# Attention's result kept in f32 and split into f16 halves in the output stage of an attention and expert kernel

## The chip, the cores and the metric

One core of one Trainium2 chip runs the whole program. The metric is the device time of one execution in microseconds (us), the median of three runs. A core has TensorE (PE, matrix products; PEld is its weight load), VectorE (DVE), ScalarE (ACT), GpSimd (POOL) and SyncE (SP), which here only issues DMAs. Each engine has a program of its own, runs it strictly in order, and waits for the others through semaphores.

## The reference

The layer norm of `h` (4 batches of 512 tokens, 256 wide) goes into two branches, and the result is the input plus both.

```python
xn = _layernorm(x)
# attention: 16 heads, low-rank queries and keys, rotary part, causal
attn = einsum('bhqd,bhkd->bhqk', q_full, k_full) * scale
attn_weights = softmax(where(causal, attn, -inf))
out = einsum('bhqk,bhkd->bhqd', attn_weights, v).transpose(0, 2, 1, 3).reshape(B, S, H * V_HEAD)
attention = out @ w_o
# experts: 64 of them, the best 8 for each token, at most 64 tokens for each expert
scores = softmax(xf @ router_w.T); topk_w, topk_idx = top_k(scores, 8)
slot_out = (silu(xb @ w_gate) * (xb @ w_up)) @ w_down * topk_w
x = x + attention + scatter_add(slot_out)
```

## The kernel before

**Stages.** Up to about 90 us the kernel normalises the input, forms the low-rank parts, combines weights and routes the tokens. Up to about 205 us it makes the queries. Then comes attention, with the experts laced into it, and from about 529 us the output stage.

**Attention and experts.** Attention works in 128 units. A unit `g` is a batch `b`, a tile `t` of 32 queries, and one half `c` of the heads. Two units of the same tile make one value group `v` (64 of them). Four units make a pair `p`, and in each of the 32 pairs two experts are computed in four steps (`experts`). The order of tiles is the table `TORDER`: the first batch goes tile 12 to 15 first, the others go 15, 0, 14, 1 and so on, so that long and short rows take turns. For a unit PE forms scores (L1150), DVE takes the row maximum (L934), ACT the exponential (L651), DVE the reciprocal of the sum (L940), POOL scales the probabilities (L459), PE transposes them (L1180), DVE and ACT copy one half each out of PSUM (L951, L659), and PE multiplies by the values (`values`, L1191) into PSUM bank 6.

**The result of a value group.** It is 128 partitions by 256 numbers in bank 6. The last product takes f16 operands, in a high and a low half for accuracy. So ACT writes the high half, the f16 copy (`o_high`, L664), and then DVE subtracts it from the f32 value still in the bank and writes the low half (`o_low`, L957). Both go to `OUTS`, which lies over the queries that are no longer needed. PE's next `values` overwrites the bank and waits for that subtraction (L1188).

**The order of each queue** is written out by hand in the `for p in range(PAIRS)` loops of ACT (L695), DVE (L997), PE (L1248) and POOL (L494). In each pair DVE has two `o_low`: one after the copy `pt_out(g + 1)` and before the expert step, one after `pt_out(g + 2)` and before `row_max(g + 5)`. POOL's loop also gathers the rows of the next experts (`fetch`, L449) and adds the finished ones to the sums in HBM by an indirect DMA (`add_rows`, L466), each waiting for the one before.

**The output stage** has 16 blocks `j` of 128 tokens, in four slots `n`. PE makes 24 matmuls for a block (`project_out`, L1276), with `OUTS` as weights, once the DVE addition of the block four before has emptied the bank. SP waits for the last expert addition and the last value group (L391), then loads for each block the input and two rows of expert sums (`load_base`, L396 and L398) and stores the result (`store`, L402); a slot's next load is issued behind its store. POOL adds the three tiles (`base`, L510 and L512). DVE adds the product to them (`finish`, L1029). ACT has nothing to do in this stage.

The loop of DVE around the subtractions is:

```python
recip(g + 2); row_max(g + 3); pt_out(g + 1)
if p > 0:
    o_low(2 * p - 1)
experts(g)
if more:
    row_max(g + 4)
recip(g + 3); experts(g + 1); pt_out(g + 2)
o_low(2 * p)
if more:
    row_max(g + 5)
```

Of the kernel before, what the change touches and what calls it, by code (L numbers as in the profile page):

```python
# [5 lines left out]
ALU = mybir.AluOpType  # L6
ACT = mybir.ActivationFunctionType
AX = mybir.AxisListType
F32 = mybir.dt.float32
F16 = mybir.dt.float16  # L10
# [4 lines left out]
P = 128  # L15
B, S, H = 4, 512, 256
# [4 lines left out]
NB = T // P  # L21
QB = S // P
HP = NH // 2
# [19 lines left out]
QT = 32  # L43
# [5 lines left out]
UNITS = B * NT * 2  # L49
# [10 lines left out]
PAIRS = E // 2  # L60
# [25 lines left out]
def mla_moe_kernel(nc, h, w_q_a, g_q_a, w_q_b, w_kv_a, g_kv_a, w_kv_b, w_o, router_w, w_gate, w_up,  # L86
# [7 lines left out]
    with ExitStack() as ctx:  # L94
        def sb(name, shape, dt):
            return ctx.enter_context(nc.sbuf_tensor(name, shape, dt))

        def sem(name):
            return ctx.enter_context(nc.semaphore(name))
# [3 lines left out]
        qreg = sb("queries", [P, B * HP * 2 * 2 * S], F16)  # L103
        Q = qreg[:, :].rearrange("p (b t c l n) -> p b t c l n", b=B, t=NT, c=2, l=2)
        QW = qreg[:, :].rearrange("p (b t c l k m q) -> p b t c l k m q", b=B, t=NT, c=2, l=2, k=4, m=2)
        OUTS = qreg[:, :].rearrange("p (r i h l w q) -> p r i h l w q", r=B, i=QB, h=2, l=2, w=HP)
        KT = sb("keys_t", [P, 2, T], F16)
        V = sb("values", [P, NB, RK], F32)
        WVO = sb("w_values_out", [P, 2, HP, H], F16)
# [72 lines left out]
        def lot(n):  # L182
            a = work[:, at[0]:at[0] + n]
            at[0] += n
            return a
# [28 lines left out]
        for _ in range(4):  # L214
# [3 lines left out]
        at[0] = 0  # L218
        MA, MB, XR, OUT = ([lot(H) for _ in range(4)] for _ in range(4))

        nmax = small[:, 0:8].rearrange("p (g s) -> p g s", s=2)
        sums = small[:, 8:16].rearrange("p (g s) -> p g s", s=2)
        rinv = small[:, 16:24].rearrange("p (g s) -> p g s", s=2)

        bank = ctx.enter_context(nc.psum_tensor("psum", [P, 8, 512], F32))
# [24 lines left out]
        s_sc, s_max, s_exp, s_rin = (sem(n) for n in ("s_sc", "s_max", "s_exp", "s_rin"))  # L250
# [1 line left out]
        s_nrmv = sem("s_nrmv")  # L252
        s_pt = [sem(f"s_pt{s}") for s in range(2)]
        s_pte = [sem(f"s_pte{s}") for s in range(2)]
        s_pv, s_ohi, s_olo = sem("s_pv"), sem("s_ohi"), sem("s_olo")

        s_w = [sem(f"s_w{q}") for q in range(4)]
        s_xb = [sem(f"s_xb{q}") for q in range(2)]
# [1 line left out]
        s_f, s_xbt, s_eg, s_hd, s_hm, s_hmt, s_y, s_add = (  # L260
            sem(n) for n in ("s_f", "s_xbt", "s_eg", "s_hd", "s_hm", "s_hmt", "s_y", "s_add"))

        s_base, s_bl, s_fin, s_o = sem("s_base"), [sem(f"s_bl{n}") for n in range(4)], sem("s_fin"), sem("s_o")
# [4 lines left out]
        def unit(g):  # L268
            b, v, c = g // (2 * NT), g // 2 % NT, g % 2
            return b, TORDER[b][v], c  # L270
# [4 lines left out]
        def blocks(t):  # L275
            return t // 4 + 1
# [5 lines left out]
        def heads(a, n=NH):  # L282
            return a.rearrange("p (h n) -> p h n", h=n)

        def after(eng, semaphore, value):

            if not isinstance(value, int) or value > 0:
                eng.wait_ge(semaphore, value)
# [231 lines left out]
        def _(act):  # L520
# [55 lines left out]
            for hd in range(NH + 1):  # L576
# [6 lines left out]
                if hd >= 2 and hd % 2 == 0:  # L583
                    act.wait_ge(s_vo, hd)
                    n = hd // 2 - 1
# [25 lines left out]
                if hd >= 8 and hd % 8 == 0:  # L611
                    n = hd // 8 - 1
# [32 lines left out]
            def exps(g):  # L645

                _, t, _ = unit(g)
                n = blocks(t) * P
                act.wait_ge(s_max, g + 1)
                for s in range(2):  # L650
                    ins = act.activation(PR[g % 4][:, s, 0:n], bank[:, 2 * (g % 2) + s, 0:n], ACT.Exp,  # L651
                                         bias=nmax[:, g % 4, s:s + 1], accum_out=sums[:, g % 4, s:s + 1])
                ins.then_inc(s_exp, 1)

            def pt_out(g):
                _, t, c = unit(g)
                n = blocks(t) * P
                act.wait_ge(s_pt[1], g + 1)
                act.activation(PT[:, c, 1, 0:n], bank[:, 5, 0:n], ACT.Copy).then_inc(s_pte[1], 1)  # L659

            def o_high(v):
                b, t, _ = unit(2 * v)
                act.wait_ge(s_pv, v + 1)
                act.activation(OUTS[:, b // 2, t // 4, b % 2, 0, :, t % 4 * QT:(t % 4 + 1) * QT], heads(bank[:, 6, 0:2 * P], HP),  # L664
                               ACT.Copy).then_inc(s_ohi, 1)

            def experts(g):
                f = g % 4
                if f == 0:
                    act.wait_ge(s_f, g + 1)  # L670
                    act.activation(XBT.rearrange("p c n -> p (c n)"), bank[:, 7, 0:H], ACT.Copy).then_inc(s_xbt, 1)
                if f == 1:
                    act.wait_ge(s_f, g + 1)
                    act.activation(EG, bank[:, 7, 0:F], ACT.Exp, scale=-1.0).then_inc(s_eg, 1)
                if f == 2:
                    act.wait_ge(s_f, g + 1)
                    act.activation(HMT[0:F, :], bank[0:F, 7, 0:P], ACT.Copy).then_inc(s_hmt, 1)
# [17 lines left out]
            for p in range(PAIRS):  # L695
                g, more = 4 * p, p + 1 < PAIRS
                exps(g + 2)
                pt_out(g)
                experts(g)
                if p > 0:  # L700
                    o_high(2 * p - 1)
                pt_out(g + 1)
                exps(g + 3)
                experts(g + 1)
                if more:
                    exps(g + 4)
                o_high(2 * p)
                pt_out(g + 2)
                experts(g + 2)
                pt_out(g + 3)  # L710
                if more:
                    exps(g + 5)
            o_high(UNITS // 2 - 1)


        @block.vector
        def _(dve):
# [232 lines left out]
                dve.wait_ge(s_pt[0], g + 1)  # L950
                dve.tensor_copy(PT[:, c, 0, 0:n], bank[:, 4, 0:n]).then_inc(s_pte[0], 1)  # L951

            def o_low(v):
                b, t, _ = unit(2 * v)
                dve.wait_ge(s_ohi, v + 1)
                o = [OUTS[:, b // 2, t // 4, b % 2, l, :, t % 4 * QT:(t % 4 + 1) * QT] for l in range(2)]
                dve.tensor_tensor(o[1], heads(bank[:, 6, 0:2 * P], HP), o[0], ALU.subtract).then_inc(s_olo, 1)  # L957

            def experts(g):
                p, f = g // 4, g % 4  # L960
# [36 lines left out]
            for p in range(PAIRS):  # L997
                g, more = 4 * p, p + 1 < PAIRS
                recip(g + 2)
                row_max(g + 3)  # L1000
                pt_out(g + 1)
                if p > 0:
                    o_low(2 * p - 1)
                experts(g)
                if more:
                    row_max(g + 4)
                recip(g + 3)
                experts(g + 1)
                pt_out(g + 2)
                o_low(2 * p)  # L1010
                if more:
                    row_max(g + 5)
                pt_out(g + 3)
                if more:
                    recip(g + 4)
                    row_max(g + 6)
                experts(g + 3)
                if more:
                    recip(g + 5)
                    pt_out(g + 4)  # L1020
            o_low(UNITS // 2 - 1)

            def finish(b, n):
                j = b * 4 + n
                dve.wait_ge(s_fin, j + 1)
                dve.wait_ge(s_base, j * 2 + 2)

                after(dve, s_out[n], b * 16)
                dve.tensor_tensor(OUT[n], bank[:, n, 0:H], XR[n], ALU.add).then_inc(s_o, 1)  # L1029

            for n in range(4):
                finish(0, n)
            with dve.Fori(1, B) as b:
                for n in range(4):
                    finish(b, n)


        @block.tensor
        def _(pe):
# [143 lines left out]
            def values(v):  # L1183
                b, t, _ = unit(2 * v)
                for s in range(2):
                    pe.wait_ge(s_pte[s], 2 * v + 2)

                after(pe, s_olo, v)  # L1188
                for k in range(blocks(t)):
                    for s in range(2):  # L1190
                        ins = pe.matmul(bank[64 * s:64 * s + 64, 6, 0:2 * P], V[:, b * QB + k, :],  # L1191
                                        PT[:, :, s, k * P:(k + 1) * P], start=(k == 0), stop=(k == blocks(t) - 1))
                ins.then_inc(s_pv, 1)
# [75 lines left out]

            def project_out(b, n):  # L1270

                after(pe, s_o, b * 4 + n - 3)
                for hp in range(HP):
                    o = [OUTS[:, b // 2, n, b % 2, l, hp, :] for l in range(2)]
                    for k, (x, w) in enumerate(((0, 0), (0, 1), (1, 0))):
                        ins = pe.matmul(bank[:, n, 0:H], o[x], WVO[:, w, hp, :], start=(hp == 0 and k == 0),  # L1276
                                        stop=(hp == HP - 1 and k == 2))
                ins.then_inc(s_fin, 1)

            pe.wait_ge(s_exp, UNITS)  # L1280
            pe.wait_ge(s_olo, UNITS // 2)
            for b in range(B):
                for n in range(4):
                    project_out(b, n)
# [29 lines left out]
```

## Time and profile before

| | |
|---|---|
| Median of 3 runs | 581.58 us (581.37 to 582.69) |
| The profiled execution | 581.47 us |
| Its span, first to last instruction | 579.6 us |
| Mean granted TensorE clock | 0.953 |
| PE busy | 531.7 us, 92% |
| DVE busy | 418.7 us, 72% |
| ACT busy | 350.2 us, 60% |
| POOL busy | 324.9 us, 56% |

The times of the profile are those of one execution, counted from its first instruction. The matmuls overlap in their records, so PE's busy time counts pipelined work. The granted clock is a share of 2.4 GHz: 1.00 is that level, 0.50 is 1.2 GHz. "Idle before" is time in which an engine had nothing in hand, with the instruction that ended it.

### The profile page before, as it was taken

How to read it: one execution, taken by the hardware profiler on the slowest of the kernel's cores; microseconds unless marked ns; L12 is line 12 of the kernel's file. 1: busy time of each engine (PE TensorE's matmuls, PEld its weight loads, DVE VectorE, ACT ScalarE, POOL GpSimd, SP SyncE). 2: the span in 40 equal slices, each digit the busy share in tenths (PEclk: the TensorE clock that was granted, in tenths of full speed). 3: DMA queues.
4: the chain of work that ended last, by engine and by line, in shares of the span. 5: the costliest groups of instructions: out<-in, count | busy, mean ns of one | idle time of the engine just before them, and what ended most of it. 6: DMA issues, size and time to landing. Idle time of an engine off the chain costs nothing.

```text
span 579.6 us, 12483 instructions
## 1 busy us (share of the span) xinstructions
PE 531.7 (92%) x4010; PEld 360.6 (62%) x4010; DVE 418.7 (72%) x1114; ACT 350.2 (60%) x1059; POOL 324.9 (56%) x461
## 2 busy tenths in 40 slices
PE   2979998998989889899999999999999999998994
PEld 1645553555555456677666777666676666776883
DVE  5657754988899778777878887888788887873111
ACT  2765643656566666777766777667776777772000
POOL 0023014888788834676755676655766566663653
PEclk9995557999999999999999999999999999999998
DMA  8995634000000130543434434343434434322764
GB/s 276 222 377 182 119 77 118 2 2 0 1 0 1 3 104 12 121 101 79 111 76 82 103 79 107 74 102 73 90 96 84 102 75 102 84 31 39 231 210 123
DMA packets 76009, 56.11 MB, mean 97 GB/s; under 512 B 28592, under 2 KB 74544, under 8 KB 75696
## 3 DMA queue, kind: packets, MB, share of 16 engines
q1 hardware_dynamic: 68816, 45.51, 28.4%
q0 software_dynamic: 6144, 9.44, 9.8%
q8 instruction: 32, 0.52, 0.4%
q10 hardware_dynamic: 992, 0.43, 0.3%
q14 instruction: 25, 0.20, 0.1%
HBM read 38.86 MB, written 13.34 MB: 90 GB/s over the span
## 4 chain that ended last, share of the span: by engine, by line
PE 45%; DVE 8%; POOL 8%; issue 6%; DMA 2%; ACT 1%; POOLq 0%; SPq 0%; DVEq 0%; ACTq 0%
PE psum L1180 13%; PE psum L1191 10%; PE psum L1159 5%; PE psum L1161 5%; PE psum L1160 5%; PE psum L1211 4%; DVE small L934 3%; POOL work L459 3%; POOL work L510 2%; POOL work L512 2%; PE psum L1221 2%; PE psum L1163 1%; PE psum L1204 1%; DVE queries L868 1%; DVE work L951 1%
## 5 line engine op out<-in xcount | busy, mean ns | idle before, releaser
L459 POOL TENSOR_SCALAR work<-work,small 128x32 f32<-128x32 f32 (+15 forms) x224 | 111.8, 519 | 65.2 <-DVE small L940 63.3
L651 ACT ACTIVATE work<-psum,small 128x512 f32<-128x512 f32 (+3 forms) x256 | 131.8, 525 | 11.7 <-DVE small L934 10.6
L934 DVE TENSOR_REDUCE small<-psum 128x2 f32<-128x832 f32 (+15 forms) x128 | 92.3, 721 | 35.7 <-PE psum L1163 34.6
L1180 PE MATMUL psum<-constants,work 128*128 128x128 f32 x640 | 96.7, 281 | 5.9 <-POOL work L459 4.1
L1180 PEld LDWEIGHTS psum<-constants,work 128*128 128x128 f32 x640 | 69.0, 141 | 35.4 <-issue 17.9
L1127 PE MATMUL psum<-work 128*128 128x512 f16 x320 | 81.6, 389 | 3.5 <-issue 3.5
L1191 PE MATMUL psum<-work,values 128*64 128x256 f32 x640 | 80.8, 381 | 2.5 <-DVE work L951 1.9
L659 ACT ACTIVATE work<-psum 128x512 f32<-128x512 f32 (+3 forms) x128 | 56.0, 437 | 37.8 <-PE psum L1180 37.5
L951 DVE COPY work<-psum 128x512 f32<-128x512 f32 (+3 forms) x128 | 61.9, 484 | 16.9 <-PE psum L1180 15.7
L1159 PE MATMUL psum<-keys_t,queries 128*128 128x448 f16 (+15 forms) x256 | 69.9, 279 | 1.4 <-DVE queries L868 1.4
L1161 PE MATMUL psum<-keys_t,queries 128*128 128x448 f16 (+15 forms) x256 | 69.9, 279 | 0.0
L1160 PE MATMUL psum<-keys_t,queries 128*128 128x448 f16 (+15 forms) x256 | 69.9, 279 | 0.0
L624 ACT ACTIVATE work<-psum 128x512 f32<-128x512 f32 x64 | 38.4, 600 | 41.7 <-DVE work L860 40.2
L1191 PEld LDWEIGHTS psum<-work,values 128*64 128x64 f32 x640 | 44.9, 137 | 26.8 <-DVE work L951 9.7
L476 POOL TENSOR_TENSOR work<-work,constants 128x256 f32<-128x256 f32 x64 | 46.6, 729 | 25.4 <-ACT work L624 25.2
L466 POOL DMA_INDIRECT moe_sums<-work,indices x32 | 51.7, 1614 | 8.6 <-issue 5.6
L868 DVE TENSOR_TENSOR queries<-psum,queries 128x512 f16<-128x512 f32 (+1 forms) x64 | 43.7, 683 | 12.2 <-ACT queries L629 12.1
L651 ACT ACTIVATION_READ_ACCUMULATOR work<-psum,small 128x1 f32 x256 | 52.1, 203 | 0.0
L1127 PEld LDWEIGHTS psum<-work 128*128 128x128 f16 (+1 forms) x320 | 31.8, 100 | 30.3 <-issue 7.7
L1163 PE MATMUL psum<-causal_mask,identity_bf 128*128 128x32 bf16 (+3 forms) x256 | 49.3, 199 | 0.0
L478 POOL TENSOR_TENSOR work<-work 128x256 f32<-128x256 f32 x64 | 46.5, 726 | 5.0
L1134 PE MATMUL psum<-constants,work 128*128 128x128 f32 x256 | 39.3, 276 | 8.8 <-POOL work L478 8.6
(140 smaller groups left out, 937.2 us busy)
## 6 DMA issues: line engine op xcount, KB each, us to landing
work<-in_L_ffn_w_gate_dram SPq DMA_DIRECT2D x32, 192.0 KB, 2.7
work<-in_L_ffn_w_up_dram SPq DMA_DIRECT2D x32, 192.0 KB, 2.9
work<-in_L_ffn_w_down_dram SPq DMA_DIRECT2D x32, 192.0 KB, 3.4
moe_sums<-queries SPq DMA_DIRECT2D x1, 4224.0 KB, 16.8
work<-moe_sums SPq DMA_DIRECT2D x32, 128.0 KB, 2.4
queries<-in_L_attn_h_dram SPq DMA_DIRECT2D x4, 512.0 KB, 8.9
queries<-in_L_attn_w_o_dram SPq DMA_DIRECT2D x1, 2048.0 KB, 26.2
token_rows<-work SPq DMA_DIRECT2D x1, 2048.0 KB, 21.6
```

The costliest lines, as they stand in the source:

```text
L459: pool.tensor_scalar(x, x, rinv[:, g % 4, s:s + 1], 1.0, ALU.mult, ALU.mult).then_inc(s_nrm[s], 1)
L651: ins = act.activation(PR[g % 4][:, s, 0:n], bank[:, 2 * (g % 2) + s, 0:n], ACT.Exp, bias=nmax[:, g % 4, s:s + 1], accum_out=sums[:, g % 4 ...
L659: act.activation(PT[:, c, 1, 0:n], bank[:, 5, 0:n], ACT.Copy).then_inc(s_pte[1], 1)
L934: dve.tensor_reduce(nmax[:, g % 4, :], bank[:, x:x + 2, 0:keys(t)], AX.X, ALU.max, negate=True)\
L951: dve.tensor_copy(PT[:, c, 0, 0:n], bank[:, 4, 0:n]).then_inc(s_pte[0], 1)
L1127: ins = pe.matmul(bank[:, n, :], x, w[c], start=(k == 0), stop=(k == 4))
L1159: pe.matmul(o[:, 0:nk], q[0], k[0], start=True, stop=False)
L1160: pe.matmul(o[:, 0:nk], q[0], k[1], start=False, stop=False)
L1161: pe.matmul(o[:, 0:nk], q[1], k[0], start=False, stop=True)
L1163: ins = pe.matmul(o[:, nk - QT:n], identb[:, :], maskb[:, 0:n - nk + QT], start=False, stop=True, skip_group_check=True)
L1180: ins = pe.transpose(bank[:, 4 + s, k * P:(k + 1) * P], PR[g % 4][:, s, k * P:(k + 1) * P], ident)
L1191: ins = pe.matmul(bank[64 * s:64 * s + 64, 6, 0:2 * P], V[:, b * QB + k, :], PT[:, :, s, k * P:(k + 1) * P], start=(k == 0), stop=(k == bl ...
```

## The change

The f16 split leaves the attention loop. There ACT only copies the bank out as f32 (`o_out`) to `OF`, which lies over the same consumed queries, and the bank is free from then on. DVE has no instruction for it in the loop. In the output stage ACT makes the high half of a whole block (128 partitions by 1024) in one instruction and DVE the low half in another, into a ring of four buffers `OHL`: the first lies over the keys, the others over the work area of attention and experts. PE waits for the low half of its block. DVE issues three low halves ahead, and then one behind each `finish`.

```diff
-        OUTS = qreg[:, :].rearrange("p (r i h l w q) -> p r i h l w q", r=B, i=QB, h=2, l=2, w=HP)
+        OF = qreg[:, :].bitcast(F32).rearrange("p (b i t h w q) -> p b i t h w q", b=B, i=QB, t=P // QT, h=2, w=HP)[:, :, :, :, 0, :, :]
...
+        OHL = [KT[:, :, 0:HP * P].rearrange("p l (w q) -> p l w q", w=HP)]
+        OHL += [lot(HP * P).bitcast(F16).rearrange("p (l w q) -> p l w q", l=2, w=HP) for _ in range(3)]
...
-            def o_high(v):
+            def o_out(v):
                 b, t, _ = unit(2 * v)
                 act.wait_ge(s_pv, v + 1)
-                act.activation(OUTS[:, b // 2, t // 4, b % 2, 0, :, t % 4 * QT:(t % 4 + 1) * QT], heads(bank[:, 6, 0:2 * P], HP),
+                act.activation(OF[:, b, t // 4, t % 4, :, :], heads(bank[:, 6, 0:2 * P], HP), ACT.Copy).then_inc(s_oc, 1)
+
+            def o_high(j):
+                b, n = j // 4, j % 4
+                if j == 0:
+                    act.wait_ge(s_sc, UNITS)
+                else:
+                    act.wait_ge(s_oc, UNITS // 2)
+                after(act, s_fin, j - 3)
+                if j == 3:
+                    act.wait_ge(s_add, 16 * PAIRS)
+                act.activation(OHL[j % 4][:, 0, :, :].rearrange("p w (t q) -> p t w q", t=P // QT), OF[:, b, n, :, :, :],
                                ACT.Copy).then_inc(s_ohi, 1)
...
                 if p > 0:
-                    o_high(2 * p - 1)
+                    o_out(2 * p - 1)
...
-                o_high(2 * p)
+                o_out(2 * p)
...
-            o_high(UNITS // 2 - 1)
+            o_high(0)
+            o_out(UNITS // 2 - 1)
+            for j in range(1, NB):
+                o_high(j)
...
-            def o_low(v):
-                b, t, _ = unit(2 * v)
-                dve.wait_ge(s_ohi, v + 1)
-                o = [OUTS[:, b // 2, t // 4, b % 2, l, :, t % 4 * QT:(t % 4 + 1) * QT] for l in range(2)]
-                dve.tensor_tensor(o[1], heads(bank[:, 6, 0:2 * P], HP), o[0], ALU.subtract).then_inc(s_olo, 1)
+            def o_low(j):
+                b, n = j // 4, j % 4
+                dve.wait_ge(s_ohi, j + 1)
+                o = [OHL[j % 4][:, l, :, :].rearrange("p w (t q) -> p t w q", t=P // QT) for l in range(2)]
+                dve.tensor_tensor(o[1], OF[:, b, n, :, :, :], o[0], ALU.subtract).then_inc(s_olo, 1)
...
                 pt_out(g + 1)
-                if p > 0:
-                    o_low(2 * p - 1)
                 experts(g)
...
                 pt_out(g + 2)
-                o_low(2 * p)
...
-            o_low(UNITS // 2 - 1)
+            for j in range(3):
+                o_low(j)
...
-            for n in range(4):
-                finish(0, n)
-            with dve.Fori(1, B) as b:
-                for n in range(4):
-                    finish(b, n)
+            for j in range(NB):
+                finish(j // 4, j % 4)
+                if j + 3 < NB:
+                    o_low(j + 3)
...
-                after(pe, s_olo, v)
+                after(pe, s_oc, v)
...
             def project_out(b, n):
 
-                after(pe, s_o, b * 4 + n - 3)
+                j = b * 4 + n
+                after(pe, s_o, j - 3)
+                pe.wait_ge(s_olo, j + 1)
                 for hp in range(HP):
-                    o = [OUTS[:, b // 2, n, b % 2, l, hp, :] for l in range(2)]
+                    o = [OHL[j % 4][:, l, hp, :] for l in range(2)]
...
             pe.wait_ge(s_exp, UNITS)
-            pe.wait_ge(s_olo, UNITS // 2)
```

## Rows read from the trace of the kernel before

**Rows 1.** Stretches: their length, busy us of PE, PEld, DVE, ACT, POOL, clock

```profile
213.00:528.00 315.00, 305.34 (x2723) 216.34 (x2718) 251.84 (x657) 225.96 (x782) 191.90 (x282) 1.00 0.37 82
...
528.00:537.20 9.20, 8.18 (x76) 7.03 (x73) 0.42 (x1) 0.38 (x1) 1.62 (x2) 1.00 0.42 85
...
537.20:571.50 34.30, 34.26 (x314) 30.47 (x312) 6.08 (x15) 0.00 (x0) 21.58 (x30) 1.00 0.72 213
```

**Rows 2.** Waits, 213 to 528 us: in total, times, longest us

```profile
PE psum L1191 <- DVE work L951: 1.9, 9, 0.3
...
PE psum L1191 <- DVE queries L957: 0.5, 2, 0.3
```

**Rows 3.** The chain that ended last, its pieces on L957: start, us

```profile
235.58 0.37 DVE queries L957
...
285.15 0.33 DVE queries L957
```

**Rows 4.** Instructions of L957 and L664: ns min/median/max, first and last start

```profile
L957 DVE TENSOR_TENSOR queries<-psum,queries x64: 411/414/423, 216.3 to 528.8; 128x256 f16<-128x256 f32 x64
...
L664 ACT ACTIVATE queries<-psum x64: 378/386/401, 215.1 to 528.4; 128x256 f16<-128x256 f32 x64
```

**Rows 5.** Instructions of L824 and L601, the same columns

```profile
L824 DVE TENSOR_TENSOR queries<-values,queries x1: 1211/1211/1211, 59.7 to 59.7; 128x1024 f16<-128x1024 f32 x1
...
L601 ACT ACTIVATE queries<-values x1: 1048/1048/1048, 55.4 to 55.4; 128x1024 f16<-128x1024 f32 x1
```

**Rows 6.** Timeline at the end of attention: start, us, engine line op [idle before]

```profile
526.79 0.38 ACT L659 ACTIVATE work<-psum 128x256 f32<-128x256 f32 x1 [0.46 <-PE psum L1180]
...
527.28 1.08 PE L1191 MATMUL psum<-work,values 128*64 128x256 f32 x8
...
527.39 0.48 DVE L980 TENSOR_SCALAR work<-psum,slot_weights 128x256 f32<-128x256 f32 x1 [0.39 <-PE psum L1221]
...
529.38 6.82 PE L1276 MATMUL psum<-w_values_out,queries 128*128 128x256 f16 x61 [1.02 <-DVE queries L957]
...
530.00 1.57 POOL L466 DMA_INDIRECT moe_sums<-work,indices  x1 [3.05 <-DMA moe_sums<-work,indices]
```

**Rows 7.** Timeline of the output stage

```profile
533.91 0.38 SPq L396 DMA_DIRECT2D work<-in_L_attn_h_dram  x1
...
538.78 0.42 DVE L1029 TENSOR_TENSOR work<-psum,work 128x256 f32<-128x256 f32 x1 [9.54 <-POOL work L512]
...
540.80 0.36 SPq L402 DMA_DIRECT2D out_dram<-work  x1
...
541.35 0.72 POOL L510 TENSOR_TENSOR work<-work 128x256 f32<-128x256 f32 x1
...
541.49 0.42 DVE L1029 TENSOR_TENSOR work<-psum,work 128x256 f32<-128x256 f32 x1 [2.29 <-POOL work L512]
...
574.07 0.42 DVE L1029 TENSOR_TENSOR work<-psum,work 128x256 f32<-128x256 f32 x1 [2.28 <-POOL work L512]
```

**Rows 8.** DVE beside POOL: timeline at 55 us, instructions of L790

```profile
55.06 3.24 DVE L790 SCALAR_TENSOR_TENSOR queries<-queries,work 128x256 f16<-128x256 f32 x4
...
55.23 2.40 POOL L437 TENSOR_TENSOR queries<-queries,constants 128x512 f32<-128x512 f32 x2 [8.83 <-DVE queries L819]
...
L790 DVE SCALAR_TENSOR_TENSOR queries<-queries,work x12: 473/478/1268, 55.1 to 69.0; 128x256 f16<-128x256 f32 x12
```

**Rows 9.** Instructions of L449

```profile
L449 POOL DMA_INDIRECT work<-token_rows,indices x16: 1125/1129/1159, 207.1 to 514.1; - x16
```

**Rows 10.** Stretches around the clock's fall and rise, as rows 1; one timeline row

```profile
39.50:43.50 4.00, 0.01 (x1) 0.01 (x1) 3.96 (x12) 0.72 (x5) 4.00 (x3) 1.00 1.09 388
...
44.50:49.00 4.50, 4.50 (x18) 2.34 (x16) 3.28 (x23) 1.64 (x5) 1.90 (x1) 0.50 1.07 380
...
89.00:95.60 6.60, 5.79 (x15) 2.15 (x16) 1.32 (x3) 1.19 (x2) 1.64 (x3) 0.54 0.67 193
...
89.81 7.07 PE L1127 MATMUL psum<-work 128*128 128x512 f16 x20 [3.46 <-issue]
```

More of the change, by code:

```diff
@@ L254, in mla_moe_kernel @@
         s_pte = [sem(f"s_pte{s}") for s in range(2)]
-        s_pv, s_ohi, s_olo = sem("s_pv"), sem("s_ohi"), sem("s_olo")
+        s_pv, s_oc, s_ohi, s_olo = sem("s_pv"), sem("s_oc"), sem("s_ohi"), sem("s_olo")
         s_w = [sem(f"s_w{q}") for q in range(4)]
```

## The prediction

> **What bounds the kernel now.** I read the busy times by stretch first. In attention (213 to 528 us) PE is busy 305.3 of 315 us, DVE 251.8: PE is the bound, and DVE is the busiest of the others [rows 1]. Then the waits of that stretch: PE waited for the subtraction L957, which the change takes out of the loop, twice and for 0.5 us together, and for DVE's copies L951 1.9 us [rows 2]. Then the chain that ended last: of its pieces in attention two are L957, 0.37 and 0.33 us [rows 3]. So the 64 subtractions are many but lie almost all in DVE's idle time or beside PE.
>
> The output stage is read from its timeline. PE starts at 529.38 [rows 6] and runs without a hole to 571.5: in the third stretch 314 matmuls take 34.3 us, so a block of 24 takes 24 x 34.3/314 = 2.62 us [rows 1]. Yet the last DVE addition starts only at 574.07, released by POOL's L512 [rows 7]. The end is set by the other chain: the last expert addition in HBM (issued at 530.00, [rows 6]), SP's loads from 533.91, POOL's two additions, DVE's `finish`, stores [rows 7]. PE has 574.07 - 571.5 = 2.6 us to spare behind it. And `finish(0)` comes as late as 538.78 [rows 7], while three blocks of PE are done by 529.38 + 3 x 2.62 = 537.2. Before, this hurt nobody, since PE first needs `finish(0)` for its fifth block.
>
> **The change, part by part.**
>
> *Attention.* DVE loses 64 x 0.414 = 26.5 us [rows 4]. What it is worth is what of it was on the chain, 0.7 us [rows 3]; PE's waits (0.5 us, [rows 2]) are the same places. Bounds: 0 (another wait was right behind) and, should DVE's queue order matter more than the chain shows, see the last rival. I take 0.7. ACT's instruction keeps its size and source, only its output is f32: 0.386 us as now [rows 4], nothing added. PE's wait for bank 6 now ends one instruction earlier; that is in the 0.5.
>
> *Start of the output stage.* Before: last `values` to 528.36, `o_high`, `o_low`, PE at 529.38 [rows 6]. After: block 0 is split before the last value group is copied out. ACT is free at 527.17, its conversion of 1024 elements takes 1.05 us [rows 5, 6]: 528.25. DVE is free at 527.87 and its subtraction takes 1.21 us [rows 5, 6]: 529.5. PE starts at 529.6, 0.2 later than now. The next two blocks follow on ACT by 531.0 and DVE by 532.4, ahead of PE (532.2 and 534.8). None of this is on the path that ends last.
>
> *Block 3: the new wait.* `o_low(3)` stands behind `finish(0)` in DVE's queue, and `finish(0)` waits for POOL's base. PE is through with block 2 at 529.6 + 3 x 2.62 = 537.5. `finish(0)` runs 538.78 to 539.20 as now [rows 7], `o_low(3)` until 540.4, PE starts block 3 at 540.5. PE stands idle for 3.0 us. Its 13 remaining blocks take 34.1 us: 574.6. Then the last `finish`, 0.1 + 0.42 us: 575.1. Before it ended at 574.07 + 0.42 = 574.5. Alone this costs 0.6 us, since PE had 2.6 to spare.
>
> *DVE against POOL.* The subtraction reads two tiles in SBUF, where it read PSUM and one tile. An operation of DVE with two inputs in SBUF, alone 0.478 us, takes up to 1.268 us, and four of them fill 3.24 us while POOL's L437 runs for 2.40 us [rows 8]. DVE's additions that read PSUM and one tile are not touched: L1029 takes 0.42 at 541.49, inside POOL's 0.72 [rows 7]. So `o_low` and POOL's base additions exclude each other, and the pace of a block becomes one addition, one subtraction, one addition and the hand-overs: 0.72 + 1.21 + 0.72 + 0.05 = 2.70 us. Walked through from block 1 (its base ready at 540.41 + 0.72 + 0.08 + 0.72 = 541.93 instead of 541.4, since `o_low(3)` is in the way): base 12 at 541.93 + 11 x 2.70 = 571.6, `finish(12)` 572.1, `o_low(15)` 573.3, PE's last block 576.0, last `finish` 576.5. Against 574.5 that is +2.0. If they did not exclude each other, the +0.6 above would stand. The page "SBUF — State Buffer" of the Trainium skill, section "SBUF: two separate sides", speaks against this change: it says that GpSimd and a VectorE operation with two SBUF inputs take one shared pair of ports as a lock, for the whole instruction, and the loser waits. By that rule the term is +2.0; the rows bear it out, in one direction at least.
>
> *The clock.* PE's idle stretch of 4.0 us (39.5 to 43.5) was followed by the fall to 0.50, and once the dense f16 matmuls of the queries had begun at 89.8 it took until 95.6 to come back, 5.8 us at 1.2 GHz [rows 10]. A stall of 3.0 us before block 3 is shorter, and PE is dense on both sides of it. Bounds: nothing, or 5.8 us at half rate, which loses 2.9 us. I take that the clock falls, because 3.0 is near 4.0 and any delay of `finish(0)` makes it longer. Then PE's last block ends at 574.6 + 2.9 = 577.5, the last `finish` at 578.0, +3.5 over now. The +2.0 of the exclusion lies beneath it and is not added.
>
> *The last expert addition.* At 530.00 POOL issues it, 1.57 us long [rows 6]; `o_low(1)` and `o_low(2)` now run from about 529.95 to 532.4. If it is held until they are through, the whole chain of loads moves by up to 2.4 us. The nearest row is the gather L449, whose longest (1159 ns) is 0.03 over its median with DVE at work beside it [rows 9], so I take 0, with 2.4 as the far end.
>
> *The rest.* ACT gets 16 x 1.05 us in a stage where it idles; hidden by PE's 2.62 a block, and without that cover 1.05 a block. DVE has 1.21 + 0.42 a block. DVE's loop is unrolled; no row prices it, and DVE waits between blocks: nothing. SP's queue is unchanged; its stores are issued 1.6 us behind `finish` (539.20 and 540.80, [rows 7]), which absorbs a small delay of one.
>
> **Sum.** -0.7 + 3.5 = +2.8 us on the profiled execution's 581.47, whose span is 579.6. It stood 0.1 us below the median of the runs: 584.3.
>
> **The rivals.**
>
> *The exclusion without the clock.* The stall is too short for the clock: -0.7 + 2.0 = +1.3, 582.9 us. For it: 3.0 is under 4.0.
>
> *Neither.* The two engines slip past one another, POOL adding while DVE waits for something else, and the clock stays: -0.7 + 0.6 = -0.1, 581.5 us. For it: POOL is idle a third of the stage (busy 21.6 of 34.3 us, [rows 1]). Against it: `o_low` follows `finish` directly, which is when the next base is due.
>
> *The expert addition is held too.* +2.4 on the forecast: 586.7. For it: the subtractions fall on exactly its time. Against: [rows 9].
>
> *Faster.* Its place is DVE's queue in attention, where a subtraction stands ahead of the row maximum of a unit to come. If one in each of 16 of the 32 pairs delayed PE, 16 x 0.414 = 6.6 us would go, and with the full cost of the output stage it comes to 581.6 - 6.6 + 3.5 = 578.5 us. It decides from 9 such pairs (3.7 us) on. For it: DVE is busy 80% of that stretch, and PE's waits do depend on it (1.9 us for L951). Against: the chain shows two pieces, not sixteen.
>
> **How the numbers follow.** About 0.2% (1.2 us) is what a measurement of this kernel can tell from no change. Chances: forecast 0.33, exclusion alone 0.17, neither 0.22, addition held too 0.10, faster 0.18. Faster by over 0.2% (below 580.4) is the last and a sliver of "neither": 0.19. Within 0.2% is the rest of "neither" and a little under half of the exclusion alone, which lies at the edge: 0.26. Slower: 0.55. The range leaves out most of "faster" and what is above the held addition: 580.2 to 586.8. The cases on the slower side alone span 582.2 to 586.8.
>
> **What would show it.** In the profile after: no DVE instruction for the split between 213 and 528 us, and attention shorter by 0.7 us (right) or by 3 and more (the last rival). PE idle for some 3 us after 72 matmuls of the output stage, released by DVE's subtraction; the granted clock 0.50 behind it (forecast) or 1.00 (rivals). Subtractions or base additions much longer than 1.21 or 0.72 us would show the exclusion; all at those lengths would refute it. A last expert addition longer than 1.6 us would show it held. If PE has no hole before its fourth block, the central step is wrong. If `finish` of the last block is still released by POOL's base, PE never became the bound.

## The result and the profile after

The changed kernel takes 583.57 us in the median, the kernel before 581.75 in the same 22 runs each. The ratio is 1.0024, with a 95% interval of 1.0013 to 1.0034: about 1.4 us slower. (The medians themselves lie 1.8 us apart.) The forecast was 584.3 us, slower.

Three pieces of the profiled execution tell where it went. First the stretches, with the columns of [rows 1]:

```profile
213.00:528.00 315.00, 304.68 (x2728) 216.79 (x2728) 230.44 (x595) 227.97 (x785) 191.96 (x282) 1.00 0.38 82
537.40:542.70 5.30, 0.20 (x2) 0.00 (x0) 1.66 (x2) 1.47 (x2) 3.15 (x4) 0.76 0.78 230
542.70:550.80 8.10, 8.06 (x55) 6.45 (x56) 5.38 (x8) 1.53 (x2) 7.87 (x8) 0.73 0.74 226
550.80:578.00 27.20, 27.20 (x251) 24.38 (x250) 16.68 (x20) 7.99 (x8) 23.50 (x22) 1.00 0.59 179
```

In attention DVE went from 251.8 to 230.4 us busy, and PE from 305.3 to 304.7. Then PE stands almost idle for 5.3 us, and behind that it issues only 55 matmuls in 8.1 us at a clock of 0.73, where 74 would be usual.

The timeline of the output stage, to be read against [rows 6, 7]:

```profile
529.58 2.78 PE L1292 MATMUL psum<-w_values_out,keys_t 128*128 128x256 f16 x24 [1.17 <-DVE keys_t L974]
529.96 2.36 DVE L974 TENSOR_TENSOR work<-queries,work 128x1024 f16<-128x1024 f32 x2 [0.52 <-ACT work L678]
530.16 2.47 POOL L469 DMA_INDIRECT moe_sums<-work,indices  x1 [3.15 <-DMA moe_sums<-work,indices]
...
534.91 0.38 SPq L399 DMA_DIRECT2D work<-in_L_attn_h_dram  x1
...
541.02 0.42 DVE L1044 TENSOR_TENSOR work<-psum,work 128x256 f32<-128x256 f32 x1 [8.71 <-POOL work L515]
541.37 1.32 DVE L974 TENSOR_TENSOR work<-queries,work 128x1024 f16<-128x1024 f32 x1
...
541.68 1.59 POOL L515 TENSOR_TENSOR work<-work 128x256 f32<-128x256 f32 x1
...
542.74 3.60 PE L1292 MATMUL psum<-w_values_out,work 128*128 128x256 f16 x16 [5.14 <-DVE work L974]
...
579.08 0.42 DVE L1044 TENSOR_TENSOR work<-psum,work 128x256 f32<-128x256 f32 x1 [2.20 <-PE psum L1292]
```

L974 is `o_low`, L1044 `finish`, L1292 PE's product, L469 the last expert addition, L513 and L515 POOL's base additions, L678 `o_high`. PE is idle for 5.14 us before block 3, which is released by the subtraction behind `finish(0)`. The last `finish` is now released by PE and ends at 579.50; before it ended at 574.5. The chain that ended last is PE's for 36.3 us:

```profile
541.02 0.42 DVE work L1044
541.45 1.25 DVE work L974
542.69 0.05 issue
542.74 36.32 PE psum L1292 x312
579.08 0.42 DVE work L1044
```

So the last addition of DVE comes 5.0 us later, and yet the span grew from 579.6 to 581.7 only. The last instructions of each engine's program explain it. These are the drains at the end of POOL's program, first of the kernel before, then of the changed one (ns, start):

```profile
L94 POOLq DRAIN  x1: 5946/5946/5946, 573.4 to 573.4; - x1
```

```profile
L94 POOLq DRAIN  x1: 5946/5946/5946, 575.1 to 575.1; - x1
```

Before, POOL's last base addition ended at 574.04, its drain at 579.4, and SP, through with its stores, waited for that:

```profile
SPq L94 <- PEq L94: 3.1, 1, 3.1
SPq L413 <- DMA out_dram<-work: 1.3, 1, 1.3
```

(This is the wait view of SP's queue for the last 10 us; the partner named is merely the last to have signalled.) In the changed kernel the same wait is 0.2 us. The kernel before had 3 us of cover behind its last store. The changed kernel has none left: SP is through with its stores at 581.5, while POOL's drain ended at 575.1 + 5.95 = 581.05, so there the last store sets the end:

```profile
L94 SPq DRAIN  x1: 13/13/13, 581.5 to 581.5; - x1
```

In the kernel before the same instruction stood at 576.5. It came 5.0 us later, and 3 us of that went into the cover.

**Where the time went, stage by stage.** Executions differ by a microsecond or two before attention begins (with the first product by the values): that was at 213.16 in the profiled run before and at 214.22 in the one after. I don't ascribe that 1.06 us to the change, for it goes both ways: f1, whose program is that of the kernel before up to there, began attention at 214.27, and e2, with the program of the changed kernel, at 213.36. So I count the output stage from the end of the last value group, and compare by intervals where the whole is meant. Each column is from the timeline of one profiled run, in us; the first two are durations, and the last four are counted from the end of the last value group.

| kernel | attention | expert addition takes | block 3 starts | PE's last block ends | POOL's last addition ends | span ends |
|---|---|---|---|---|---|---|
| before | 315.2 | 1.57 | 8.9 | 43.1 | 45.7 | 51.2 |
| after | 314.2 | 2.47 | 14.3 | 50.6 | 47.3 | 53.3 |
| e1_four_ahead | 314.2 | 2.53 | 9.0 | 46.1 | 46.5 | 52.0 |
| e2_free_addition | 314.2 | 1.57 | 12.4 | 47.2 | 45.6 | 51.2 |
| e3_no_subtraction | 314.1 | 1.57 | 8.4 | 43.9 | 45.7 | 51.2 |
| e4_no_base | 314.2 | 2.55 | 13.2 | 49.9 | 46.0 | 52.6 |
| f1_pool_early | 315.2 | 1.57 | 8.9 | 43.1 | 42.1 | 47.7 |
| f2_warm | 314.3 | 2.56 | 14.1 | 48.3 | 45.8 | 51.4 |
| f3_before_queues | 315.3 | 1.57 | 8.9 | 43.1 | 39.7 | 46.0 |
| f4_after_queues | 314.2 | 1.90 | 9.7 | 51.3 | 54.5 | 60.1 |
| g1_after_ordered | 314.2 | 1.99 | 9.8 | 44.1 | 43.1 | 48.7 |
| g2_after_sp_relief | 314.3 | 2.56 | 14.2 | 50.3 | 47.5 | 53.0 |
| h1_after_full | 314.3 | 1.87 | 9.7 | 44.0 | 39.7 | 46.8 |

The change: 1.0 us less in attention, 2.1 us more behind it, 1.1 us slower by the profiles, 1.4 by the ratio.

### The profile page after: what moved, and what is told of

It is laid out like the page before. It is cut to its first block, busy times and chain, and to the rows that moved or that the text cites. A ratio compares the mean times of both kernels' runs of the same rounds, so it can differ in the third digit from the quotient of the medians.

```text
span 581.7 us, 12445 instructions
## 1 busy us (share of the span) xinstructions
PE 533.6 (92%) x4010; PEld 362.0 (62%) x4010; DVE 416.9 (72%) x1066; ACT 366.8 (63%) x1075; POOL 337.3 (58%) x461
## 4 chain that ended last, share of the span: by engine, by line
PE 51%; DVE 8%; POOL 4%; issue 3%; DMA 2%; ACT 1%; SPq 0%; POOLq 0%; DVEq 0%; ACTq 0%
PE psum L1194 13%; PE psum L1205 10%; PE psum L1292 6%; PE psum L1173 5%; PE psum L1175 5%; PE psum L1174 5%; PE psum L1225 4%; DVE small L951 3%; POOL work L462 2%; PE psum L1235 2%; PE psum L1177 1%; PE psum L1218 1%; DVE queries L885 1%; DMA first_by_slot<-first_tokens 1%; DVE work L968 1%
## 5 line engine op out<-in xcount | busy, mean ns | idle before, releaser
L469 POOL DMA_INDIRECT moe_sums<-work,indices x32 | 52.5, 1642 | 8.9 <-issue 5.7
L481 POOL TENSOR_TENSOR work<-work 128x256 f32<-128x256 f32 x64 | 46.5, 726 | 5.0
```

## The experiments

**e1_four_ahead.** DVE's order in the changed kernel.

```diff
-            for j in range(3):
+            for j in range(4):
                 o_low(j)
...
                 finish(j // 4, j % 4)
-                if j + 3 < NB:
-                    o_low(j + 3)
+                if j + 4 < NB:
+                    o_low(j + 4)
```

> The changed kernel with one more low half ahead: o_low(3) before finish(0), and o_low(j + 4) behind finish(j). Theory (the output stage pays, through the stall before block 3 that DVE's order makes): block 3 starts at about 537.5 us instead of 542.7, and PE now waits before block 4 for o_low(4), until about 542.9, a stall of 2.7 us instead of 5.1. The last DVE addition comes 2.6 us earlier or a little more (3 to 4.5 if the clock no longer falls). About 2.5 us faster than the changed kernel, ratio to before 0.997 to 1.000. Rival (the stall is covered, and the loss is in the longer POOL and DVE operations alone): the same time as the changed kernel, ratio 1.002.

Ratio 1.0018 (1.0004 to 1.0033). The wait moved as expected: block 3 starts at 9.0 and PE waits before block 4 instead, for 2.7 us, in this view of PE's waits in the output stage:

```profile
PE psum L1292 <- DVE keys_t L974: 3.8, 2, 2.7
```

The clock stayed at 1.00 after it. PE's last block ends 4.5 us earlier than in the changed kernel, but the span only 1.3, since now POOL's last addition and drain set it. So the stall before block 3 is made by DVE's order. The ratio is a miss: it lies above what I expected, where the rival had put it, and doesn't tell this kernel from the changed one (1.0024). By its profile (-1.0 in attention, +0.8 behind it) the kernel should be level with before. That difference of about 1 us between profile and ratio stays open. What speaks for the theory is the wait that moved in the trace, not the time.

**e2_free_addition.** One wait more for DVE.

```diff
             for j in range(3):
+                if j == 1:
+                    dve.wait_ge(s_add, 16 * PAIRS)
                 o_low(j)
```

> The changed kernel with DVE waiting for the last expert addition before o_low(1), so that the two do not meet. Theory (the subtractions hold the addition of experts, 2.47 us instead of 1.6, and with it all loads): the addition takes 1.6 us again, the first load of the output stage is issued 0.9 us earlier (534.0 instead of 534.9), PE waits 3 us before block 1 but only some 1.3 us before block 3, and the last addition of DVE comes 1 to 3 us earlier. Ratio to before 0.998 to 1.002. Rival (the addition was late for another reason, the DMA before it): it stays at 2.4 us, and the run is as the changed kernel or slower, 1.002 to 1.006, for the wait before block 1.

Ratio 0.9989 (0.9972 to 1.0005). The last expert addition takes 1.57 us again:

```profile
529.20 1.57 POOL L469 DMA_INDIRECT moe_sums<-work,indices  x1 [3.10 <-DMA moe_sums<-work,indices]
```

The first load is issued 5.6 us behind the last value group, as before the change, and not 6.5. PE waits 3.0 us before block 1, hardly before block 3 (0.2 us, where I had expected 1.3), and there is no fall of the clock. The output stage ends at 51.2, as before the change, and of the change only the gain in attention is left. The subtractions hold the expert addition: the only edit is that they don't meet it, and its length is back.

**e3_no_subtraction.** In the kernel before, both `o_low` calls in the loop and the last one are gone, and PE waits for `s_ohi` in place of `s_olo`.

> The kernel before with the low halves of attention's result left out: no subtraction, PE waits for the high half instead; that part of the product then works on stale numbers. Theory (attention gains only what of the subtraction is on the chain, and the output stage is bound by its loads, not by when PE starts): attention 0.7 to 1.0 us shorter, nothing more from the output stage, ratio 0.9980 to 0.9990. Rival (26.5 us less of DVE are worth several us in attention, and the changed kernel hides that behind a larger loss): 4 us or more, ratio below 0.993.

Ratio 1.0004 (0.9989 to 1.0019). The profile shows attention at 314.1 us, 1.0 shorter, exactly as in the changed kernel, and the output stage at 51.2. The rival is out: 64 subtractions of 0.41 us are worth 1.0 us of attention. That PE began the output stage half a microsecond sooner brought nothing. The ratio is a miss: its interval stops just short of the 0.998 that 1.0 us would give, so the 1.0 us rests on the profiles. It does exclude several microseconds.

**e4_no_base.** POOL's operands cut to one column.

```diff
-                pool.tensor_tensor(XR[n], XR[n], MA[n], ALU.add).then_inc(s_base, 1)
+                pool.tensor_tensor(XR[n][:, 0:1], XR[n][:, 0:1], MA[n][:, 0:1], ALU.add).then_inc(s_base, 1)
```

> The changed kernel with POOL's two base additions of each block made on one column of 256 (the expert sums are left out of the rest), so that they take almost no time. Theory (exclusion costs little after the first blocks, since DVE and POOL together still fit in PE's 2.62 us for a block; the stall and the clock set the end): all subtractions at 1.21 us, the stall before block 3 shorter by the 1.5 us of the first base, the end 1.5 us earlier than in the changed kernel, ratio 0.999 to 1.001. Rival (exclusion sets the pace of the whole stage): 3 us or more earlier, ratio below 0.998.

Ratio 1.0017 (1.0005 to 1.0029), 0.7 us less than the changed kernel by the profiles, where I had expected 1.5, and a miss by the ratio too (0.999 to 1.001 expected); PE's stall is 4.0 us instead of 5.1, and the clock falls all the same. The rival's 3 us are out. The instructions of the subtraction and of POOL's first addition (ns min/median/max):

```profile
L974 DVE TENSOR_TENSOR work<-queries,work x12: 1212/1216/1226, 530.5 to 571.4; 128x1024 f16<-128x1024 f32 x12
```

```profile
L513 POOL TENSOR_TENSOR work<-work x16: 190/192/1218, 540.0 to 574.5; 128x1 f32<-128x1 f32 x16
```

In the changed kernel the same subtractions took 1214/1338/1755. And an addition of one column, 0.19 us alone, takes up to 1.22, one subtraction's length: it waits for all of it. Exclusion works both ways: each engine is held by the other. Its price here is small, for the stage is paced by PE, which goes on at 2.62 us a block.

**f1_pool_early.** The kernel before, with the base of the last block on DVE.

```diff
+            def finish_last():
+                dve.wait_ge(s_bl[3], B * 48)
+                dve.tensor_tensor(XR[3], XR[3], MA[3], ALU.add).then_inc(s_last, 1)
+                dve.wait_ge(s_last, 1)
+                dve.tensor_tensor(XR[3], XR[3], MB[3], ALU.add).then_inc(s_last, 1)
...
```

> The kernel before with the two base additions of the last block moved from POOL to DVE, nothing else. Theory (the span ends 5.3 us after POOL's last addition, for the drain at the end of its program, and not with the last store, which has 3 us to spare): POOL's last addition is block 14's, 2.7 us earlier, the drain ends that much earlier, and the whole becomes 2.5 to 3 us faster, ratio 0.995, with the last DVE addition where it was or 0.5 us earlier. Rival (the drain waits for something else, the end of the stores or of the other engines, and is only as long as that): no change, 1.000.

Ratio 0.9965 (0.9949 to 0.9981), which is 2.0 us (1.1 to 3.0). By the profiles it is more: POOL's last addition ends 3.6 us earlier relative to the value group and the span 3.6 us too, with the drain as long as ever:

```profile
L94 POOLq DRAIN  x1: 6084/6084/6084, 570.9 to 570.9; - x1
```

The drain ends 5.3 us behind POOL's last operation here, as in all 13 profiles. It does not wait for the stores: the last `finish` came only 1.9 us earlier, and the drain 3.6. Why the ratio shows less than the profile stays open.

**f2_warm.** The changed kernel, PE busy through the stall.

```diff
+                    if (b, n) == (0, 3):
+                        for _ in range(40):
+                            pe.matmul(bank[:, 4, 0:H], WVO[:, 0, 0, 0:P], WVO[:, 0, 1, :], start=True, stop=True)
                     project_out(b, n)
```

> The changed kernel with 40 matmuls on numbers that nobody reads, between block 2 and block 3, in PE's stall; they take 4.4 us of its 5.1. Theory (the stall makes the granted clock fall, which costs PE 2.1 us on blocks 3 and 4; then most of it hides beneath POOL's last addition and its drain): the clock stays at 1.00 after the stall, PE's last block ends 48.6 us behind the last value group instead of 50.6, and the span gets only 0.5 to 0.8 us shorter, ratio to before 1.001. Rival (without the cover the 2 us would be seen in full): ratio 0.998 or 0.999. Rival (the clock is not set by the stall): it falls all the same, ratio 1.002.

Ratio 0.9995 (0.9983 to 1.0006). The stretches around and behind the stall:

```profile
536.00:541.00 5.00, 5.00 (x48) 4.36 (x45) 1.05 (x2) 2.08 (x3) 2.52 (x4) 1.00 0.83 236
541.00:550.00 9.00, 8.46 (x79) 7.46 (x78) 6.27 (x9) 2.31 (x3) 8.71 (x8) 1.00 0.75 230
```

The clock stays at 1.00, so the stall is what made it fall. I had the price wrong, though, with 0.5 to 0.8 us. PE's last block ends 2.3 us earlier, and the span 1.9, nearly all of it: POOL's last addition comes 1.5 us earlier too. Its base waits for loads into slots that DVE's `finish` frees, and these `finish` wait for PE. POOL's drain covers a late last block, not a late middle one.

**f3_before_queues.** The kernel before with SP relieved: `load_x` loads the input of a block, `load_sums` its two rows of expert sums, and the stores are issued by ACT.

```diff
-            sp.wait_ge(s_add, 16 * PAIRS)
-            sp.wait_ge(s_pv, UNITS // 2)
...
+            sp.wait_ge(s_pv, UNITS // 2)
+            for n in range(4):
+                load_x(n, n)
+            sp.wait_ge(s_add, 16 * PAIRS)
+            for n in range(4):
+                load_sums(n, n)
...
+            def store(j):
+                act.wait_ge(s_o, j + 1)
+                act.dma_start(out_d[:, one(j), :].rearrange("p a n -> p (a n)"), OUT[j % 4]).then_inc(s_out[j % 4], 16)
```

> The kernel before with SP relieved in the output stage: the four first loads of the input are issued before the wait for the last expert addition, and the stores come from ACT's queue. Theory (SP's queue of 64 issues sets the loads, these POOL's last addition, and this with its drain the end): SP keeps ahead, PE's 16 blocks of 2.62 us become the bound, the last DVE addition ends 43.7 us behind the last value group instead of 46.1, POOL is through several us before that, and the span is 5 us shorter, ratio 0.991. Rival (the loads are bound by their landing or by the ring of four slots, not by issue): 1 us or less, ratio above 0.998.

Ratio 0.9930 (0.9911 to 0.9949), 4.1 us, somewhat less than expected; 5.3 us by the profile. POOL is through at 39.7, and PE and the last store set the end.

**f4_after_queues.** The same for the changed kernel, with five low halves ahead (`o_low(j + 5)` behind `finish(j)`), two buffers over the keys and `o_low(2)` behind the expert addition.

> The changed kernel with the same relief of SP, two of the four buffers of halves over the keys so that two blocks can be split before the last value group, o_low(2) behind the last expert addition, and five low halves issued ahead of finish(0). Theory (the change's attention is 1.0 us shorter, and its output stage costs nothing once no subtraction stands behind finish(0), meets the expert addition, or lets the clock fall): the expert addition takes 1.6 us, no stall over 1 us, ratio 0.989 to 0.991, up to 1 us better than the kernel before with the same queues. Rival (DVE and POOL exclude each other and pace the stage once SP doesn't): block after block takes 2.7 us or more, ratio 0.993 or above.

Ratio 1.0139 (1.0114 to 1.0164): a miss, 8 us slower than before. From block 7 on almost every block takes 3.2 to 3.7 us. The waits in the output stage:

```profile
ACT keys_t L674 <- DVE work L1052: 16.0, 5, 6.6
ACT work L674 <- DVE work L1052: 11.5, 5, 2.6
DVE work L980 <- ACT work L674: 9.6, 6, 1.6
...
PE psum L1300 <- DVE work L1052: 5.7, 9, 0.9
```

L674 is `o_high`, L1052 `finish`, L980 `o_low`. ACT's `o_high(j + 6)` stood behind its store of block `j + 1`, that waited for `finish(j + 1)`, which stood behind `o_low(j + 5)` in DVE's queue. The next `o_low` then waited for that `o_high`: a circle of store 0.38, `o_high` 1.06, `o_low` 1.22, `finish` 0.42 us and hand-overs. The fault is in my edit and says nothing of the change itself.

**g1_after_ordered.** f4 with the circle opened.

```diff
-                if j + 5 < NB:
-                    o_low(j + 5)
+                if 0 < j < NB - 4:
+                    o_low(j + 4)
```

> f4 with the low halves in another order: five before finish(0), none behind it, and then o_low(j + 4) behind finish(j) (in f4 it was o_low(j + 5)). Theory (in f4 a circle had formed: finish, store from ACT, o_high behind that store, o_low, next finish, 0.4 + 1.05 + 1.22 + 0.42 us and hand-overs, 3.2 us for a block): the circle is open, since o_high(j + 4) waits for nothing but block j of PE and stands ahead of store(j); blocks at 2.62 us, PE's last block some 43.7 us behind the last value group, ratio 0.989 to 0.992, faster than f3 by the 1.0 us of attention less half a microsecond of a wait before block 2. Rival (DVE and POOL exclude each other so much that DVE can't keep up once PE has no hole): blocks at 2.7 to 3.2 us, ratio 0.994 to 1.010.

Ratio 0.9961 (0.9948 to 0.9975). PE runs as hoped (last block at 44.1, one hole of 0.6 us), yet the whole is a miss: it is 2.4 to 4 us behind what I expected. It lies within the rival's range, but not through longer blocks of PE, as the rival had it. The timeline of POOL shows why:

```profile
546.95 1.59 POOL L513 TENSOR_TENSOR work<-work 128x256 f32<-128x256 f32 x1
548.50 0.72 POOL L511 TENSOR_TENSOR work<-work 128x256 f32<-128x256 f32 x1
549.30 1.59 POOL L513 TENSOR_TENSOR work<-work 128x256 f32<-128x256 f32 x1
550.85 0.72 POOL L511 TENSOR_TENSOR work<-work 128x256 f32<-128x256 f32 x1
```

Here every second addition is held by a subtraction (12 of the 32 in the whole stage), so a base takes 2.35 us. That is less than PE's 2.62, so it holds no block up. But POOL's last addition ends at 43.1 instead of f3's 39.7, and the drain follows it.

**g2_after_sp_relief.** The changed kernel, its order of low halves kept, with the queues of f3.

> The changed kernel with SP relieved as in f3 (first loads of the input before the wait for the expert addition, stores from ACT) and its own order of low halves. Theory (the change delays the last DVE addition by some 5 us, and in the changed kernel 3 of them lie beneath POOL's last addition and drain, which SP's issues set): now that this cover is gone, the 5 us show against f3. The last DVE addition is 50 to 51 us behind the last value group, as in the changed kernel, the whole is 3.5 to 4.5 us slower than f3 and about as the kernel before, ratio 0.999 to 1.002. Rival (the stall hangs on SP's queue and goes with it): near f3, ratio 0.991 to 0.994.

Ratio 1.0043 (1.0029 to 1.0056). What gave the kernel before 5.3 us by the profiles gives the changed one 0.3 (53.0 against 53.3), and by the ratios it gives 4.1 us and nothing: the stall and the fallen clock are there as ever, and both PE's end (50.3) and POOL's (47.5) hang on them. Against f3, which was measured on another chip, it is 6.5 us slower by the medians, more than the 3.5 to 4.5 that I expected. The full price of the change shows only where SP's queue no longer covers it.

**h1_after_full.** g1, with the bases of the last two blocks on DVE as in f1.

> g1 with the base additions of the last two blocks on DVE. Theory (in g1 POOL's additions, held by the subtractions to a pace of 2.35 us, end 43.1 us behind the last value group and the drain behind them sets the end, 48.7): POOL is through two blocks earlier, the end goes to the last store, 46.5 to 47 us behind the last value group, 1.7 us faster than g1, ratio 0.992 to 0.994, level with f3 (46.0, but 1.0 us more in attention). Rival (g1 is bound by PE and its last store already): ratio 0.996.

Ratio 0.9914 (0.9898 to 0.9931), 577.40 us: level with f3 (577.65 us, on another chip), whose interval overlaps. By the stages too the two are level: h1 is 1.0 us shorter in attention and 0.9 us longer behind it. So the change can be made to cost nothing once what it does behind attention is off the path; that it pays is not shown.

## Why the prediction came out as it did

**Attention, right.** 0.7 us was forecast from the chain, 1.0 measured, in every kernel without the subtraction in the loop. The chain named two pieces among 64, and this was the right way to price a busy engine that is not the bound.

**Block 3 behind `finish(0)`, right, mis-sized.** PE's wait was 5.14 us, not 3.0. Of the 2.1 us more, 0.9 are the expert addition, held from 1.57 to 2.47 us. I had priced that at nothing, by the gather in [rows 9]; this step failed, and e2 shows it. Those rows could not tell: beside the 16 gathers the trace has DVE operations that read PSUM or one tile in SBUF (L934, L940, L970, L972, L974), and none that subtracts one SBUF tile from another. 0.1 is the subtraction, 1.32 instead of 1.21. The rest is mostly the landing of the first loads: from SP's first issue to POOL's first addition 3.2 us passed before and 4.5 after. Over the other kernels with SP's old queue it is 3.2 to 4.6, e3 among the long ones, so I don't ascribe it to the change; its cause stays open.

**DVE against POOL, right in kind, mis-sized.** The lock is shown by e4 and by 1.59 us for an addition of 0.72. The page "SBUF — State Buffer" of the Trainium skill, section "SBUF: two separate sides", states such a lock between a VectorE operation with two SBUF inputs and a GpSimd operation that reads SBUF. The traces agree, down to the loser waiting the whole instruction (1.22 for 0.19 us). But a block costs 2.35 us and not my 2.70: the first addition of the next block fits in while DVE is at `finish`, which reads PSUM. So exclusion never set PE's pace. It acted through POOL's end instead (g1).

**The clock, right by luck.** It fell to 0.50 for 6.8 us, from 2.6 us after the hole's beginning. But the forecast let it fall behind a stall of 3.0 us, because that is near 4.0, and a stall of that length did not bring it down: it stayed at 1.00 after 2.7 us in e1 and 3.0 us in e2. It fell because the stall was longer than forecast; I had allowed for that only in half a sentence ("any delay of `finish(0)` makes it longer"). With the stall as forecast, the rivals' 1.00 would have been right. PE's 13 last blocks took 36.3 us instead of 34.2: 2.1 us, where I had taken 2.9. With PE kept busy it did not fall (f2).

**The end of the program, wrong.** "The end is set by the other chain: ... POOL's two additions, DVE's `finish`, stores" left out the last link. The span of the kernel before ended with POOL's drain, 5.3 us behind its last addition, with 3 us to spare for the last store; that of the changed kernel ends with the last store. So of the 5.0 us by which `finish` came later, 2.1 reached the end, where the sum had put 3.5 in full. I had stopped reading at the last busy instruction. Two errors met here: the delay was underestimated by 1.5 us, the cover ignored at 2.9. They partly cancel, so it is in part luck that the total, +2.8 forecast and 1.4 measured, lies within the range.

## What to carry to other kernels

When work moves from a full stage to an empty one, look at what it will stand behind there in each queue: a subtraction behind a `finish` that waits for a DMA made PE idle for 5 us, and PE's next 4.3 us ran at half clock. Price the removed part by the chain, not by its busy time. And read the trace to the very last instruction of every engine, drains included: the time from there to the end decides which lateness costs anything, and it gave a gain here for two additions moved to DVE (f1, 2.0 us by the ratio).

## What the hardware showed that I had not expected

- POOL's program ended with a drain of 5.4 to 6.1 us in every run, 5.3 us of it behind its last operation, whether that was a full addition or the one-column addition of e4.
- A subtraction on DVE with both inputs in SBUF held POOL's indirect DMA: 2.47 to 2.56 us instead of 1.57 while two of them ran back to back, 1.87 to 1.99 when the last of them ended 0.4 to 0.5 us after it began (f4, g1, h1).
- PE idle for 5.1 us (4.0 in e4, 5.0 in g2) was followed by the level 0.50 for 6.8 us; after holes of 2.7 (e1) and 3.0 us (e2) the clock stayed at 1.00.
